# Three score rounds a pair of batches in place of four, and another order of work in the second and last steps

## The diff under test

The scores of a pair come in three rounds in place of four. A round has three, three and two groups of four heads; in the first two pairs two, three and three. The value products between rounds are 12 and 12 in place of 8, 8 and 8. Maxima are signalled by group. In the second step, `wp`'s and `l`'s low parts are made in halves between other work, the attention output's high and low parts come ahead of them, and the demodulation of pair 0 moves behind the first score eviction of pair 2. In the last step GpSimd normalizes one group of the second batch, ScalarE one and VectorE two (before: GpSimd two, VectorE two), VectorE takes all maxima ahead of the first reciprocal, and the bias, the turned blocks and the last projections have other places. The placing of pair 6's blocks and its query parts also move. The diff, cut to its core:

```diff
...
@@ -290,7 +291,15 @@
         LAST = Pair(PAIRS - 1)
-        ROUNDS = 4
+        ROUNDS = 3
+        GROUPS = 2 * NC
+
+
+        def round_groups(p, r):
+            return (((0, 1), (2, 3, 4), (5, 6, 7)) if p.k < 2 else ((0, 1, 2), (3, 4, 5), (6, 7)))[r]
+
+        def heads_of(g):
+            return slice(HC * (g % NC), HC * (g % NC) + HC)
...
@@ -398,9 +407,12 @@
                     move_p(p, 0)
-                move_p(p, 1)
+                if p.at(1).k < LAST.k:
+                    move_p(p, 1)
                 sp.wait_ge(xb_done, p.count(1, 1))
                 load_x(p.at(1))
+                if p.at(1).k == LAST.k:
+                    move_p(p, 1)
...
@@ -514,20 +529,18 @@
                     add_bias(p.at(-1))
-                if ahead and p.k > 1:
+                if ahead and back:
                     normalize(p, 1, range(1))
...
                 if not ahead:
-                    normalize(p, 1, range(2))
+                    normalize(p, 1, range(1, 2))
                 if back:
                     scale_y(p.at(-1), 1)
-                if not ahead:
-                    add_bias(p)
                 if p.k == 0:
...
                 if ahead:
-                    normalize(p, 1, range(1 if p.k > 1 else 0, NC))
+                    normalize(p, 1, range(min(p.k, 1), NC))
                     if p.k == 1:
@@ -574,8 +587,9 @@
                 b = r // 2
-                act.wait_ge(max_done, p.count(ROUNDS, r + 1))
                 for h in half_of_heads(r % 2):
+                    if h % HC == 0:
+                        act.wait_ge(max_done, p.count(GROUPS, NC * b + h // HC + 1))
                     last = nc.scalar.activation(S[b][:, h, :], S[b][:, h, :], ACT.Exp, bias=nmax[:, b, h:h + 1], scale=-1.0,
@@ -672,23 +686,31 @@
                 if p.k == 1:
-                    exps(p, 3)
+                    return finish_second_step(p)
                 keep_k_hi(p.at(1), 0)
                 keep_aT_hi(p.at(-1), 0)
-                if p.k == 1:
-                    keep_k_hi(p.at(1), 1)
                 keep_aT_hi(p.at(-1), 1)
-                if p.k > 1:
-                    exps(p, 3)
-                    keep_k_hi(p.at(1), 1)
+                exps(p, 3)
+                keep_k_hi(p.at(1), 1)
                 keep_yx_hi(p.at(-1), 0)
                 keep_yx_hi(p.at(-1), 1)
-                if p.k == 1:
-                    act.wait_ge(dn_step, 1)
-                    nc.scalar.activation(dn_r, dn_u, ACT.Sqrt).then_inc(dn_root, 1)
-                    act.wait_ge(proj_done, p.at(-1).count(2, 2))
                 keep_q_hi(p.at(1), 0)
                 keep_q_hi(p.at(1), 1)
+
+            def finish_second_step(p):
+
+                keep_aT_hi(p.at(-1), 0)
+                exps(p, 3)
+                keep_k_hi(p.at(1), 0)
+                keep_aT_hi(p.at(-1), 1)
+                keep_k_hi(p.at(1), 1)
+                keep_yx_hi(p.at(-1), 0)
+                act.wait_ge(proj_done, p.at(-1).count(2, 2))
+                keep_q_hi(p.at(1), 0)
+                keep_yx_hi(p.at(-1), 1)
+                keep_q_hi(p.at(1), 1)
+                act.wait_ge(dn_step, 1)
+                nc.scalar.activation(dn_r, dn_u, ACT.Sqrt).then_inc(dn_root, 1)
@@ -704,6 +726,14 @@
+            def normalize_last(p):
+
+                act.wait_ge(rz_done, p.count(2, 2))
+                for h in range(HC):
+                    s = S[1][:, h, 0:P]
+                    last = nc.scalar.activation(s, s, ACT.Copy, scale=rz[:, 1, h:h + 1])
+                last.then_inc(norm_act, 1)
+
             def last_step(p):
@@ -711,10 +741,11 @@
                 keep_aT_hi(p.at(-1), 1)
-                exps(p, ROUNDS - 1)
+                exps(p, 3)
                 keep_turned(0, 1)
+                normalize_last(p)
+                keep_turned(0, 3)
                 keep_yx_hi(p.at(-1), 0)
-                keep_turned(0, 3)
                 keep_yx_hi(p.at(-1), 1)
@@ -761,28 +792,33 @@
-                b, first = r // 2, r % 2 * (H // 2)
-                if p.k and r % 2 == 0:
-                    dve.wait_ge(blocks_done, p.at(-1).count(2, b + 1))
+                groups = round_groups(p, r)
                 dve.wait_ge(s_done, p.count(ROUNDS, r + 1))
...
                     dve.wait_ge(causal_ready, 2)
-                scores = att[:, :, 0:2 * KPAD].rearrange("p j (n k) -> p j n k", n=2)[:, :, :, 0:KEYS]
-                nc.vector.tensor_tensor(
-                    S[b][:, first:first + H // 2, :].rearrange("p (n j) k -> p j n k", j=HC), scores,
-                    causal_scale[:].unsqueeze(1).unsqueeze(1).to_broadcast([P, HC, 2, KEYS]),
-                    ALU.mult).then_inc(s_kept, 2)
-
-            def row_max(p, r, part=slice(0, H // 2)):
-
-                b, heads = r // 2, half_of_heads(r % 2)[part]
+                for b in range(2):
+                    own = [n for n, g in enumerate(groups) if g // NC == b]
+                    if not own:
+                        continue
+                    if p.k:
+                        dve.wait_ge(blocks_done, p.at(-1).count(2, b + 1))
+                    scores = att[:, :, 0:3 * KPAD].rearrange("p j (n k) -> p j n k", n=3)[:, :, own[0]:own[-1] + 1, 0:KEYS]
+                    heads = slice(heads_of(groups[own[0]]).start, heads_of(groups[own[-1]]).stop)
+                    nc.vector.tensor_tensor(
+                        S[b][:, heads, :].rearrange("p (n j) k -> p j n k", j=HC), scores,
+                        causal_scale[:].unsqueeze(1).unsqueeze(1).to_broadcast([P, HC, len(own), KEYS]),
+                        ALU.mult).then_inc(s_kept, len(own))
+
+            def row_max(p, *groups):
+
                 dve.wait_ge(floor_done, p.count(1, 1))
-                dve.wait_ge(s_kept, p.count(2 * ROUNDS, 2 * r + 2))
-                for h in heads:
-                    last = nc.vector.tensor_tensor_reduce(
-                        out=S[b][:, h, :], in0=S[b][:, h, :], in1=maskb[:, p.slot, b, :], scale=1.0, scalar=HIGHEST,
-                        op0=ALU.add, op1=ALU.min, accum_out=nmax[:, b, h:h + 1])
-                if part.stop == H // 2:
+                for g in groups:
+                    b = g // NC
+                    dve.wait_ge(s_kept, p.count(GROUPS, g + 1))
+                    for h in range(heads_of(g).start, heads_of(g).stop):
+                        last = nc.vector.tensor_tensor_reduce(
+                            out=S[b][:, h, :], in0=S[b][:, h, :], in1=maskb[:, p.slot, b, :], scale=1.0, scalar=HIGHEST,
+                            op0=ALU.add, op1=ALU.min, accum_out=nmax[:, b, h:h + 1])
                     last.then_inc(max_done, 1)
...
@@ -953,36 +993,35 @@
                 keep_scores(p, 0)
-                row_max(p, 0)
+                row_max(p, 0, 1)
+                transpose_blocks(p.at(-1), 1)
                 keep_scores(p, 1)
-                transpose_blocks(p.at(-1), 1)
+                row_max(p, 2, 3, 4)
                 keep_scores(p, 2)
-                row_max(p, 1)
-                keep_scores(p, 3)
-                row_max(p, 2)
+                row_max(p, 5)
                 take_demod_sum()
...
                 keep_v(p, 1)
-                row_max(p, 3)
+                row_max(p, 6, 7)
                 invert_sum(p, 0)
-                keep_stage_lo(wp_hi, wp_lo, wp_st, wp_hi_done, wp_lo_done)
+                keep_wp_lo(0)
+                keep_aT_lo(p.at(-1), 0)
+                keep_wp_lo(1)
+                invert_sum(p, 1)
                 keep_k_lo(p.at(1), 0)
-                keep_aT_lo(p.at(-1), 0)
-                invert_sum(p, 1)
+                keep_aT_lo(p.at(-1), 1)
                 keep_k_lo(p.at(1), 1)
-                keep_stage_lo(l_hi, l_lo, l_stage, l_hi_done, l_lo_done)
-                keep_aT_lo(p.at(-1), 1)
-                transpose_blocks(p, 0)
                 first_residual(p.at(-1), 0)
+                keep_l_lo(0)
                 first_residual(p.at(-1), 1)
+                keep_l_lo(1)
                 keep_yx_lo(p.at(-1), 0)
                 keep_yx_lo(p.at(-1), 1)
+                keep_q_lo(p.at(1), 0)
+                transpose_blocks(p, 0)
+                keep_q_lo(p.at(1), 1)
                 invert_demod_root()
-                keep_q_lo(p.at(1), 0)
-                keep_q_lo(p.at(1), 1)
                 transpose_blocks(p, 1)
-                dve.wait_ge(dn_newton, 4)
-                demodulate(p.at(-1), A)
@@ -994,14 +1033,17 @@
                     keep_scores(p, r)
-                    row_max(p, r)
+                    if p.k == 2 and r == 0:
+                        dve.wait_ge(dn_newton, 4)
+                        demodulate(p.at(-2), A)
+                    row_max(p, *round_groups(p, r))
                 keep_scores(p, ROUNDS - 1)
...
                 keep_v(p, 1)
-                row_max(p, ROUNDS - 1, slice(0, HC))
+                row_max(p, 6)
                 keep_aT_lo(p.at(-1), 0)
-                row_max(p, ROUNDS - 1, slice(HC, H // 2))
+                row_max(p, 7)
```

(83 more changed lines are left out.)

## The program it belongs to

```python
def attention(word, image, mask, ...):          # word (128, 128, 512), image (128, 512), 16 heads of 32
    q, k, v = split(word @ c_attn_w + c_attn_b)
    k = concat([image @ uk_w.T + uk_b, k])      # 129 keys
    v = concat([image @ uv_w.T + uv_b, v])
    scores = einsum('bhqd,bhkd->bhqk', q, k) / sqrt(32)
    scores = where(causal, scores, -10000.0) + mask
    attn = softmax(scores)
    return einsum('bhqk,bhkd->bhqd', attn, v) @ c_proj_w + c_proj_b

def modulated(E_, y, weight):                   # weight (512, 512)
    w = weight * y[:, None, :] / sqrt(512)
    w = w * rsqrt(sum(w * w, axis=2) + 1e-08)
    return einsum('boi,bil->bol', w, E_.reshape(b, 512, 128)).reshape(b, 128, 512)

x = x + attention(x, cond, mask, ...)
x = x + modulated(x, cond, weight)              # x (128, 128, 512)
```

## Where the time went without the edit

| | |
|---|---|
| time, median of 3 runs | 326.18 us (324.43 to 341.84) |
| the profiled execution's own time | 324.29 us |
| span of its slowest core (core 0); the others | 322.6 us; 318.2 to 321.5 us |
| PE busy | 300.1 us (93%) |
| DVE busy | 270.8 us (84%) |
| ACT busy | 180.6 us (56%) |
| POOL busy | 130.6 us (40%) |
| granted TensorE clock, mean of core 0 | 0.989 |
| chain that ended last, by engine | PE 54%, DVE 22%, ACT 6%, DMA 5%, issue 4%, POOL 4% |

### One profiled run, no edit

How to read it: one execution, slowest core, us unless ns; L and a number is a source line. 1 busy time by engine, 2 the same in 40 slices (tenths; PEclk the granted TensorE clock), 3 DMA queues, 4 the chain that set the end, 5 groups by cost and what they waited for, 6 DMA issues and landing times.

```text
span 322.6 us, 8053 instructions; the slowest of 8 cores (318.2 to 322.6 us)
## 1 busy us (share of the span) xinstructions
PE 300.1 (93%) x2934; PEld 262.0 (81%) x2934; DVE 270.8 (84%) x847; ACT 180.6 (56%) x700; POOL 130.6 (40%) x119
## 2 busy tenths in 40 slices
PE   7898998998789999999999999999999998878896
PEld 7786697787587889888997999798988897666686
DVE  0737898998889998899879997999889988799673
ACT  2725888788054974097427762495429730975220
POOL 2000055309294429413870559052922292058200
PEclk9995999999999999999999999999999999999999
DMA  6989625540645704571357315750454135300103
GB/s 182 284 252 231 233 72 139 150 122 1 230 101 145 255 26 105 147 225 68 73 147 204 118 41 125 184 192 18 100 148 154 61 89 139 103 0 2 65 3 130
DMA packets 23576, 40.85 MB, mean 127 GB/s; under 512 B 4800, under 2 KB 7744, under 8 KB 23152
## 3 DMA queue, kind: packets, MB, share of 16 engines
q1 hardware_dynamic: 21040, 36.92, 39.8%
q10 hardware_dynamic: 2496, 3.41, 4.2%
HBM read 21.41 MB, written 4.23 MB: 79 GB/s over the span
## 4 chain that ended last, share of the span: by engine, by line
PE 54%; DVE 22%; ACT 6%; DMA 5%; issue 4%; POOL 4%; ACTq 2%; SPq 2%; DVEq 0%
PE B L1161 9%; DVE S L782 6%; DMA xb<-in_wqkv 5%; PE att L1071 5%; PE att L1072 5%; PE att L1073 5%; PE A L1071 5%; PE att L1180 5%; PE A L1072 4%; PE A L1073 4%; ACT S L579 4%; DVE S L771 3%; PE B L1071 3%; POOL S L472 3%; PE B L1073 3%
## 5 line engine op out<-in xcount | busy, mean ns | idle before, releaser
L579 ACT ACTIVATE S<-S,nmax 128x129 f32<-128x129 f32 x256 | 99.4, 394 | 60.9 <-DVE nmax L782 51.8
L472 POOL TENSOR_TENSOR S<-S,rz 128x512 f32<-128x512 f32 x62 | 73.3, 1207 | 119.5 <-DVE rz L791 119.5
L782 DVE CUSTOM_DVE_ANT_0 S<-S,maskb 128x129 f32<-128x129 f32 x256 | 76.9, 364 | 2.9 <-DVE S L771 0.2
L579 ACT ACTIVATION_READ_ACCUMULATOR S<-S,nmax 128x1 f32 x256 | 48.9, 191 | 0.0
L1071 PE MATMUL att<-xT_hi,w_hi 128*128 128x256 f32 x168 | 48.2, 287 | 0.0
L1072 PE MATMUL att<-xT_lo,w_hi 128*128 128x256 f32 x168 | 47.5, 283 | 0.0
L1073 PE MATMUL att<-xT_hi,w_lo 128*128 128x256 f32 x168 | 47.5, 283 | 0.0
L771 DVE TENSOR_TENSOR S<-att,causal_scale 128x1032 f32<-128x1032 f32 x32 | 39.3, 1227 | 3.2 <-issue 1.7
L1071 PE MATMUL A<-yx_hi,l_hi 128*128 128x256 f32 x112 | 32.0, 286 | 2.5 <-DVE yx_lo L732 2.5
L1071 PEld LDWEIGHTS att<-xT_hi,w_hi 128*128 128x128 f32 x168 | 32.2, 191 | 1.4 <-issue 1.2
L1072 PEld LDWEIGHTS att<-xT_lo,w_hi 128*128 128x128 f32 x168 | 32.2, 192 | 0.2
(11 more groups left out here) (172 smaller groups left out, 764.2 us busy)
## 6 DMA issues: line engine op xcount, KB each, us to landing
pT<-pB SPq DMA_DIRECT2D x112, 64.0 KB, 2.0
xin<-in_x SPq DMA_DIRECT2D x8, 512.0 KB, 5.4
vrow<-v_rows SPq DMA_DIRECT2D x8, 512.0 KB, 4.1
xT<-in_xt SPq DMA_DIRECT2D x7, 512.0 KB, 6.9
out<-xb SPq DMA_DIRECT2D x7, 512.0 KB, 6.0
pT<-wp_st ACTq DMA_DIRECT2D x48, 64.0 KB, 2.1
pT<-wp_st SPq DMA_DIRECT2D x48, 64.0 KB, 2.1
S<-in_wqkv SPq DMA_DIRECT2D x4, 512.0 KB, 8.2
```

Source lines behind the costliest of these rows:

```text
L472: nc.gpsimd.tensor_tensor(s, s, rz[:, b, heads].unsqueeze(2).to_broadcast([P, HC, P]), ALU.mult).then_inc(norm_done, 1)
L579: last = nc.scalar.activation(S[b][:, h, :], S[b][:, h, :], ACT.Exp, bias=nmax[:, b, h:h + 1], scale=-1.0, accum_out=zsum[:, b, h:h + 1])
L782: last = nc.vector.tensor_tensor_reduce(out=S[b][:, h, :], in0=S[b][:, h, :], in1=maskb[:, p.slot, b, :], scale=1.0, scalar=HIGHEST, op0=A ...
```

## Forecast, written ahead of the run

The prediction took TensorE, without slack, to bound the middle and VectorE to set the end. Gains of 3 us in the second step and 2 us in the last, off about 325 us, gave 320.2 us, range 316.0 to 325.0.

## On the chip

The edit saved 3.2% of the run time.

The changed kernel took 314.24 us (median of 4 runs, 313.26 to 314.51) beside 325.31 us for the kernel before (median of 4 runs, 322.95 to 341.84). The ratio is 0.9683 with a 95% interval of 0.9647 to 0.9719: 3.2% faster, about 10.3 us. (The kernel before's run of 341.84 us fell in a slower state of the chip and isn't in the ratio.) The profiled execution of the changed kernel took 314.05 us; its slowest core, core 2, spans 311.9 us, the others 308.3 to 310.9 us.

What follows compares the result with a forecast made beforehand.

Steps and rivals of the forecast that it cites:

- the last step, counted as 2 us: Last step, where VectorE sets the end: taking all maxima first removes most of a 3.3 us excess; 2 us counted.
- the slow maxima: Last step: four maxima took 1.12 us each where others took 0.29, an excess of 3.3 us, most of which should go.
- Counted as nothing: Pairs 2 to 6: TensorE has no slack and its products stay the same, so three rounds give about nothing.
- Counted as 3 us: Second step: the new order wins 4 of 4.8 idle us, less 1 us for the low part of x.
- The warning that the wait might only move: Second and last steps: TensorE's wait only moves and GpSimd's normalization ends as late, so about 325 us, no change.

## Looking back

### Why the prediction was wrong in size and right in direction

The prediction was 320.2 us in a range of 316.0 to 325.0 us, with 0.28 for faster by over 2%. The kernel took 314.24 us, ratio 0.9683: faster by 3.2%, twice the forecast gain of 5 us and below the range.

**The main cause.** About two thirds of the gain is the last step, which fell from 52.6 to 46.0 us (median core, from pair 7's first score eviction to the end), and 4.9 of these 6.6 us are the order of work inside it. With the last step's order put back alone it took 50.8 us and the kernel 319.57 us (ratio 0.9878). The largest single piece of that order that was run alone is that VectorE takes its last maxima ahead of the reciprocal that releases GpSimd's normalization. With this one line put back the kernel took 318.14 us (ratio 0.9828), four maxima took 1.12 us each in place of 0.29, as long as GpSimd's own instructions of about 1.1 us beside them, TensorE waited 2.3 us for a low part behind them, and the step took 48.3 us, or 49.8 us where the granted clock then fell to 0.50.

**The step that failed: the last step, counted as 2 us, measured 6.6 us.** The forecast named one mechanism there, the slow maxima: 3.3 us in excess, counted as 2 us because later normalization gives some back. That term was about right: put back alone, the slow maxima cost 2.3 us (3.8 us where the clock falls too). What failed is that the sum for the last step had no other term, though its stretch of 23 us showed 5.6 us in which TensorE had nothing to do. Three more of TensorE's waits stood in it (1.4 us for the low part of yx, 1.2 for turned weights, 0.4 for an attention output) and they don't come back with the slow maxima; they come back with the whole order. The whole order is 4.9 us, so 2.3 us are its other places, beside 0.3 us for ScalarE's share of the normalization. The sum also left out how the last step is entered: four in place of eight block moves on ScalarE's queue and the query's low part ahead of the transpose gave 1.0 us in it and 1.2 us in pair 6 (put back alone: 47.0 and 32.3 us). Three rounds alone gave the last step 0.3 us (52.3 us).

**Counted as nothing, measured 3.1 us: pairs 3 to 6.** It was said that TensorE, busy 34.00 of 34.00 us, had no slack, so fewer rounds could give nothing. Each of pairs 3 to 5 fell from 34.56 to 34.01 us and pair 6 from 32.57 to 31.13 us, 3.1 us in all. Busy is not the same as full speed: a change between the 130-column score matmuls and the 512-column value matmuls and back costs some 0.3 us that count as busy. Three rounds alone gave 0.27 us a pair. Another 0.27 us came from a finer wait for the output projection's low parts, also inside "busy", and 1.2 us of pair 6 from its handover.

**Counted as 3 us, measured 1.0 us: the second step.** Its 3 us were put down to the new order, which should end waits of 3.7 us for the attention output's low part. The waits are gone, but 2.3 us of them went with three rounds alone, before any new order. Other waits grew in their place: for the low part of yx from 1.1 to 2.0 us by the new order, and for VectorE to read the demodulation's sum from 0.2 to 0.7 us before to 1.6 to 1.9 us with three rounds. And behind the wait of 2.0 us the granted clock, 1.00 ahead of it, fell to 0.50 on four of eight cores. The step took 40.7 us on cores without the fall and 42.9 us with it; the kernel before took 42.9 us at the median, three rounds alone 42.2 us. The warning that the wait might only move was in part right for this step, though it named the low part of x, for which core 6 alone waited, 0.5 us; it was right for no other step. With the second step's order put back alone the kernel took 314.47 us (ratio 0.9731).

In the Trainium skill, the page "SBUF — State Buffer", section "SBUF: two separate sides", says that VectorE's instructions with two SBUF inputs and GpSimd's share a port pair as an exclusive lock, where whichever starts first holds it for its whole instruction and the other blocks, if the GpSimd instruction reads SBUF. The trace agrees: a maximum reads S and maskb, both in SBUF, and took 1.12 us beside GpSimd instructions that read SBUF and followed each other every 1.1 us, as one that waits for a whole instruction would.

The page "TensorE: Matmul & The Clock Gate" of the Trainium skill, section "What's actually happening", says that the array's clock is throttled to 1.2 GHz when it has been idle and that activity releases it. The trace agrees on both levels: 1.00 while TensorE was busy, 0.50 behind waits of 2.0 and 2.3 us, though not on every core with the same wait (four of eight in the changed kernel).

### What to carry to other kernels

When a stage at the end of a kernel shows its bottleneck engine idle, price every wait in it and not only the first: here the one that was priced gave 2.3 us and the step 6.6 us. Look in VectorE's rows for instructions of two SBUF inputs that now and then last as long as one of GpSimd's: moving them ahead of the semaphore that starts GpSimd is one line, and here it was worth 2.3 to 3.8 us. It pays where TensorE waits behind them: pairs 3 to 5 have three such slow maxima each in both kernels, and TensorE doesn't wait there. And don't read "busy 34.00 of 34.00" as full speed: compare the starts of matmuls at the borders between kinds of work, and do fewer and larger blocks.

### What the runs showed of the hardware

- Identical waits of TensorE had different ends on cores of one execution. After the same 2.0 us wait, which ended between 86 and 89 us, cores 0, 2, 4 and 5 of the changed kernel went to a granted clock of 0.50 and cores 1, 3, 6 and 7 stayed at 1.00; the step differed by 2.2 us. Over the five profiled kernels with this wait 28 of 40 cores fell, and none of 16 where it was 1.1 us (three rounds alone, and the second step's order put back). After the same 2.3 us wait in the last step (maxima put back), cores 0, 1, 2 and 5 fell and the others didn't, for 1.5 us. As the slowest core is timed, one fallen core is enough to lengthen the time. The second step's median moved by 1 us between kernels that have it in the same order, which is why the stages, and not the device times alone, carry the attributions here.
- Issuing eight 64 KB DMAs from ScalarE's queue held its list for 5.84 us, four for 2.42 us: 0.6 to 0.7 us each. With pair 6's handover alone as before, the first exponential of the last pair began 3.3 to 5.1 us behind the first eviction, by core, in place of 2.9 us.
- A score-to-value border cost TensorE about 0.3 us, there and back, all of it counted as busy in the profile.
- In the profiled execution of the changed kernel the rows show a granted clock of 0.81 on all eight cores, from about 18 us on and for 5 to 15 us, with TensorE at work; the seven other profiled executions show only 1.00 and 0.50.
